# A slot of its own for every step, the short convolution and the layer weights folded into TensorE products, and norms centred by their mean product

## The diff under test

- The order: the rounds go. Each step of each engine has a time in a table; the time of a step of unit n is START[n] + STRETCH[n] times it, and each engine emits all steps of all units sorted by that time. ScalarE loads a function table wherever the next step needs the other one.
- The convolution: VectorE's four multiply-adds over the projected tokens go. Two DMAs copy the normed tokens of a pair, the second a token later, into a tile of 128 partitions, and two accumulated matmuls with weights multiplied by the taps give the convolved projection. ScalarE adds the bias for the product and for the tanh.
- The norms: their mean product multiplies with the centring matrix (identity less mean) and ScalarE copies the centred tokens out of PSUM, where VectorE subtracted the mean.
- Folded weights, made once at the start: g1 and b1 into the first MLP layer, the second MLP layer, the skip and the batch norm's scale into one product with the output projection. The steps yn, skip, xi and Wo go; vh goes from VectorE to ScalarE, and so does mx.
- The experts' b2 term is a matmul into the bank of the final transposes; the first expert's result starts the sum.
- GpSimd takes the product with C for 12 of 16 states, before for 8; its ring of state tiles has 5 places, before 3. The tile of normed tokens has 3 buffers, before 2.

```diff
-PERIOD = 32
+SIZES = [[512, 512], [512, 512], [512, 512], [512, 512]]
 EXP, GELU = "natural_log_exp_and_others", "gelu_and_others"
-TABLE_SLOTS = 8
-FIRST = 18
-POOLED = [s for s in range(NS) if s % 2]
-BLOCK = 1
-BLOCKS = TILES // BLOCK
...
-def schedule():
-    steps = list(FRONT)
-    for p in range(PAIRS):
-        steps += [(at + PAIR_AFTER * p, e, f"{name}{p}") for at, e, name in PAIR]
-    for i in range(TILES):
-        at, pair, state = FIRST + i, i // NS, i % NS
-        burst, place = divmod(i, TABLE_SLOTS)
-        steps += [(FIRST - 2 + TABLE_SLOTS * burst + place / 2, ACTE, f"a{i}")]
-        steps += [(at - 0.3, DVE, f"b{i}"), (at, DVE, f"h{i}"), (at + 0.71, DVE, f"k{i}")]
-        if state in POOLED:
...
+TABLE = {
+    SP: """
...
+    ACTE: """
+        xc:23.1257 lnv:24.4036 rs:24.4169 xn:27.8041 th0:29.8796 cv0:30.6429 bc0:31.7215 ab0:32.1071 ex0:32.2953
+        mx0:32.7453 ln0:33.4092 tz0:35.5453 a0:36.7791 a1:36.9034 a2:37.2041 a3:37.5062 cv1:38.2561 th1:39.9859
+        a4:41.1349 a5:41.7594 a6:41.8077 a7:42.7097 a8:43.6884 a9:45.421 a10:46.096 a11:46.6055 a12:46.9641
+        a13:47.1689 bc1:48.1681 ab1:49.4643 mx1:49.536 ex1:50.2007 ln1:50.4121 a14:51.3638 a15:51.4588 tz1:54.2249
+        a16:56.1115 a17:56.2101 a18:56.2355 a19:56.5333 a20:57.0455 a21:59.9094 a22:60.2124 a23:60.3799 a24:62.7216
+        a25:63.2468 a26:63.9174 a27:65.0503 a28:65.9319 a29:65.9537 a30:65.9937 a31:68.5828 yc:77.4998 vl:79.4913
+        vr:79.6579 gf0:80.3963 gf1:83.9288 gf2:85.7735 gf3:87.3474 tb:89.4876 vh:89.6517 tc:93.6784 tln:94.9333
+        trs:95.004 gexp:98.055 gl0:98.3012 gl1:98.35 gl2:98.8961 gl3:99.0367 gl4:99.1368 gl5:99.5849 gl6:101.7814
+        gl7:101.9156 gl8:103.4116 gl9:103.802 gl10:104.0273 gl11:104.6907 wTev:107.5713 gl12:107.9175 gl13:108.6313
+        gl14:109.1662 gl15:111.7388 gl16:112.276 gl17:113.9003 gl18:115.7704 gl19:117.2289 gl20:117.4456
+        gl21:118.5406 gl22:119.0099 gl23:119.9349 gl24:122.3031 gl25:122.4849 gl26:124.463 gl27:125.3029
+        gl28:126.4229 gl29:127.5095 gl30:127.5856 gl31:127.6376
+    """,
+    DVE: """
+        fold0:-188.9625 fold2:21.4649 xs0:29.0046 w0:32.4938 dtt0:35.4448 zs0:37.1725 u0:38.3933 b0:38.7162
+        b1:38.8024 h0:39.2402 halo:39.2502 g0:39.7839 k0:39.9027 b2:40.3256 h1:40.5933 h2:40.6864 k1:40.6882
...
+START = [-42.28572, -10.02426, 22.11045, 54.02538, 86.0197, 117.8967, 149.77087, 181.67546]
+STRETCH = [1.00379, 1.00173, 0.9995, 0.99991, 0.99894, 1.00001, 1.00152, 1.0014]
...
+def order_of(engine):
+    steps = [(START[un.n] + STRETCH[un.n] * float(entry.split(":")[1]), -un.n, entry.split(":")[0])
+             for entry in TABLE[engine].split() for un in UNITS if un.has(entry.split(":")[0])]
+    return [(UNITS[-n], name) for _, n, name in sorted(steps, key=lambda step: step[:2])]
...
-def round_of(engine):
-    mine = [(at % PERIOD, int(at) // PERIOD, name) for at, e, name in STEPS if e == engine]
-    if engine == ACTE:
-        for at in range(0, PERIOD, TABLE_SLOTS):
-            mine += [(at - 0.01, None, EXP), (at + TABLE_SLOTS / 2 - 0.01, None, GELU)]
-    return [(window, name) for _, window, name in sorted(mine, key=lambda step: step[0])]
...
+def table_set(step):
+    if step[:2] in ("th", "tz", "tb", "gf", "gl"):
+        return GELU
+    if step in ("lnv", "rs", "vl", "vr", "tln", "trs", "gexp") or step[:2] in ("ex", "ln") or step[1:].isdigit():
+        return EXP
+    return None
...
-        xn = sb("xn", HALVES, T)
-        xskip = sb("xskip", HALVES, T)
-        XC = sb("XC", HALVES, PAIRS, HALO + T)
+        xn = sb("xn", XBUFS, HALO + T)
+        taps = sb("taps", PAIRS, HALO + T)
+        wconv = sb("wconv", 2, P)
...
-        NA, NG, NH = 8, 2, 3
+        NA, NG, NH = 8, 2, 5
...
+                elif name in ("T0", "T1"):
+                    pair = int(name[1])
+                    sp.wait_ge(*made(un, "xn"))
+                    if n:
+                        sp.wait_ge(halo_kept, n)
+                    if un.follows(1):
+                        sp.wait_ge(*made(un, f"wx{pair}", 1))
+                    mine = slice(pair * P // PAIRS, (pair + 1) * P // PAIRS)
+                    sp.dma_start(taps[0:P // 2, pair, 0:HALO + w], xn[mine, un.x, 0:HALO + w]).then_inc(taps_in[pair], 16)
+                    sp.dma_start(taps[P // 2:P, pair, 1:HALO + w], xn[mine, un.x, 0:HALO + w - 1]).then_inc(taps_in[pair], 16)
...
-                    nc.tensor.matmul(G0[:, :], m("onesC"), X[:, :], start=True, stop=True).then_inc(on(name), 1)
+                    nc.tensor.matmul(G0[:, 0:w], m("cenC"), X[:, 0:w], start=True, stop=True).then_inc(on(un, name), 1)
...
-                    if pair == 0:
-                        pe.wait_ge(*made(un, "xn"))
-                    else:
+                    pe.wait_ge(taps_in[pair], 32 * (n + 1))
+                    if pair:
                         pe.wait_ge(*made(un, "zs0"))
-                    nc.tensor.matmul(G0[:, :], m("winx")[half, :], xn[half, q, :], start=True, stop=True)\
-                        .then_inc(on(name), 1)
+                    nc.tensor.matmul(G0[:, 0:w], wconv[:, 0, :], taps[:, pair, HALO:HALO + w], start=True, stop=False)
+                    nc.tensor.matmul(G0[:, 0:w], wconv[:, 1, :], taps[:, pair, 1:1 + w], start=False, stop=True)\
...
+                elif name == "fold3":
+                    pe.wait_ge(*made(un, "fc1g"))
+                    for k in range(G):
+                        part = slice(k * DM, (k + 1) * DM)
+                        nc.tensor.matmul(PD[:, k * P:(k + 1) * P], m("fc2T")[part, :], WoS[part, :], start=True, stop=True,
+                                         tile_position=(k * DM, 0)).then_inc(on(un, f"WF{k}"), 1)
+                        pe.wait_ge(*made(un, f"WF{k}"))
+                    nc.tensor.matmul(PU[0][:, 0:1], WoS[:, :], v("bfc2"), start=True, stop=True)
+                    nc.tensor.matmul(PU[0][:, 1:2], m("fc1", rows=DM), v("b1")[0:DM, :], start=True, stop=True)\
+                        .then_inc(on(un, name), 1)
                 elif name[:2] == "xp":
...
+                        pe.wait_ge(*made(un, "yr"))
                         pe.wait_ge(*made(un, "vl"))
+                        if n == 0:
+                            pe.wait_ge(*made(un, "fold4"))
                     else:
...
-                        last = nc.tensor.matmul(G1[:, :], m("fc2", at=k * P, width=P), hf[:, k, :],
-                                                start=k == 0, stop=k == G - 1)
-                    last.then_inc(on(name), 1)
-                elif name == "Wo":
-                    pe.wait_ge(*made(un, "xi"))
-                    nc.tensor.matmul(G1[:, :], m("Wo"), xi, start=True, stop=True).then_inc(on(name), 1)
+                        nc.tensor.matmul(G1[:, 0:w], WF[:, k, :], hf[:, k, 0:w], start=k == 0, stop=False)
+                    nc.tensor.matmul(G1[:, 0:w], skipWo[:, :], xn[:, un.x, HALO:HALO + w], start=False, stop=True)\
+                        .then_inc(on(un, name), 1)
...
-                    nc.tensor.matmul(G1[:, :], m("onesC"), x1[:, q, :], start=True, stop=True).then_inc(on(name), 1)
+                    nc.tensor.matmul(G1[:, 0:w], m("cenC"), x1[:, q, 0:w], start=True, stop=True).then_inc(on(un, name), 1)
...
-                elif name == "b2w":
-                    pe.wait_ge(*made(un, "wTev"))
-                    for s in range(SUB):
-                        last = nc.tensor.matmul(G1[:, s * P:(s + 1) * P], wT[0:E, s * P:(s + 1) * P],
-                                                m("b2", rows=E), start=True, stop=True)
-                    last.then_inc(on(name), 1)
...
                     pe.wait_ge(*made(un, f"cb{E - 1}"))
-                    for s in range(SUB):
-                        last = nc.tensor.transpose(PD[:, s * P:(s + 1) * P], acc[:, q, s * P:(s + 1) * P], m("ident"))
-                    last.then_inc(on(name), 1)
+                    pe.wait_ge(*made(un, "wTev"))
+                    nc.tensor.matmul(PD[:, 0:w], m("b2", rows=E), wT[0:E, q, 0:w], start=True, stop=False)
+                    for s in range(un.sub):
+                        last = nc.tensor.matmul(PD[:, s * P:(s + 1) * P], acc[:, q, s * P:(s + 1) * P], m("ident"),
...
+            act.preload_act_table_set(EXP)
+            loaded = [EXP]
+            def load_set(name):
+                if name and name != loaded[0]:
+                    act.preload_act_table_set(name)
+                    loaded[0] = name
...
+                if name == "xc":
+                    act.wait_ge(*made(un, "mean"))
+                    nc.scalar.copy(xc[:, 0:w], G0[:, 0:w]).then_inc(on(un, name), 1)
...
+                    nc.scalar.activation(cv[:, 0:w], G0[:, 0:w], ACT.Identity, bias=cbh[:, 0:1]).then_inc(on(un, name), 1)
...
+                elif name[:2] == "mx":
+                    act.wait_ge(*made(un, f"dt{pair}"))
+                    if pair:
+                        act.wait_ge(*made(un, "dtt0"))
+                    elif un.follows(1):
```

(178 more changed lines are left out.)

623 lines of the change are left out of this document (305 added, 318 removed), and 3 rows, old and new, of the table STAGES.

## The program it belongs to

```python
# conv block, on _ln_c(x); groups of DM=32 channels, 4 groups, DI=64, NS=16, KC=4
x_norm = layernorm(x_flat, g_norm, b_norm)          # (B, L, 128) -> 4 groups of 32 channels
xz = xs @ W_in.T;  xc, z = split(xz)
xc = silu(causal_depthwise_conv4(xc, W_conv) + b_conv)
x_dbl = xc @ W_xproj.T                              # dt, B, C
dt = softplus(x_dbl[..., :RK] @ W_dt.T + b_dt)
h_t = exp(dt * A) * h_(t-1) + dt * B_t * xc_t       # 16 states for each of 64 x 4 channels
y = sum_n h * C_t + xc * D_par;  y = y * silu(z)
yn = layernorm(y @ W_outp.T, g_norm1, b_norm1)
yn = gelu(yn @ W_fc1.T + b_fc1) @ W_fc2.T + b_fc2
y = silu(batchnorm((yn + skip_scale * xs) @ W_out.T))
x = x + y
# mixture of experts, on _ln_t(tokens): E=8, H=512, two experts of a token weighted
w = softmax of the two largest of (t @ Wg + bg), zero elsewhere
x = t + sum_e w[:, e] * (gelu(t_n @ W1[e] + b1[e]) @ W2[e] + b2[e])
```

## Baseline

| what | value |
|---|---|
| median of 3 runs | 1186.8 us (1183.49 to 1187.37) |
| the profiled execution, its own time | 1188.6 us |
| its span | 1186.8 us |
| mean granted TensorE clock | 0.86 |
| TensorE busy (matmul) | 839.1 us (71%) |
| VectorE busy | 864.8 us (73%) |
| ScalarE busy | 632.3 us (53%) |
| GpSimd busy | 586.8 us (49%) |
| function table loads in the groups | 88, 112.9 us |

### Its profile

The page is one execution under the profiler, slowest core; times in us unless marked ns, Lnnn a source line. Parts: engine busy times, 40 slices in busy tenths (PEclk is TensorE's granted clock), DMA queues, the critical chain, the costliest instruction groups (busy, mean ns, idle before and its releaser), DMA issues. The chain is left out here.

```text
span 1186.8 us, 11520 instructions
## 1 busy us (share of the span) xinstructions
PE 839.1 (71%) x3142; PEld 460.4 (39%) x3142; DVE 864.8 (73%) x1402; ACT 632.3 (53%) x854; POOL 586.8 (49%) x460
## 2 busy tenths in 40 slices
PE   3213146567967788777977788678876887789897
PEld 1000011144434444443434434454444434564565
DVE  2678888898598985898689976898689868831211
ACT  3552645365445565465546566466556454544455
POOL 0365767656455574555565573556556464530000
PEclk9999998588687878878878878788978868899999
DMA  4664555344433553354433563354433543200000
GB/s 191 223 189 126 187 152 178 119 164 134 127 115 105 182 150 113 110 158 148 134 131 113 158 176 97 111 166 123 151 129 122 167 151 108 88 1 1 10 1 9
DMA packets 79104, 148.79 MB, mean 125 GB/s; under 512 B 9024, under 2 KB 9024, under 8 KB 78656
## 3 DMA queue, kind: packets, MB, share of 16 engines
q1 hardware_dynamic: 79040, 148.06, 39.6%
HBM read 143.83 MB, written 4.19 MB: 125 GB/s over the span
## 5 line engine op out<-in xcount | busy, mean ns | idle before, releaser
L639 ACT ACTIVATE hm<-PU,vec 128x512 f32<-128x512 f32 x256 | 175.3, 687 | 285.8 <-PE PU L477 284.4
L495 PEld LDWEIGHTS PD<-W,hm 128*128 128x128 f32 x2048 | 267.6, 203 | 124.2 <-issue 124.2
L477 PE MATMUL PU<-tn,W 128*128 128x512 f32 x512 | 305.5, 711 | 1.9 <-ACT hm L639 1.7
L495 PE MATMUL PD<-W,hm 128*128 128x128 f32 x2048 | 276.6, 289 | 36.8 <-DVE acc L963 36.8
L672 POOL TENSOR_TENSOR h<-h,CR 128x512 f32<-128x512 f32 x128 | 168.3, 1315 | 141.5 <-DVE S L837 90.0
L586 ACT ACTIVATE a<-dt,vec,negA 128x512 f32<-128x512 f32 x256 | 190.9, 801 | 11.4 <-DVE h L855 6.7
L681 POOL TENSOR_TENSOR yacc<-yacc,g 128x512 f32<-128x512 f32 x112 | 146.9, 1312 | 80.4 <-DVE g L877 74.5
L837 DVE TENSOR_TENSOR S<-U,BR 128x512 f32<-128x512 f32 x256 | 174.2, 680 | 1.5
L963 DVE SCALAR_TENSOR_TENSOR acc<-PD,wts,acc 128x128 f32<-128x128 f32 x256 | 71.5, 341 | 141.6 <-PE PD L495 141.6
L681 POOL TENSOR_TENSOR yacc<-yacc,h 128x512 f32<-128x512 f32 x128 | 168.8, 1319 | 9.5
L477 PEld LDWEIGHTS PU<-tn,W 128*128 128x128 f32 x512 | 100.5, 224 | 141.4 <-issue 92.2
(11 more groups left out here) (116 smaller groups left out, 864.3 us busy)
## 6 DMA issues: line engine op xcount, KB each, us to landing
BR<-rows SPq DMA_DIRECT2D x256, 256.0 KB, 4.1
CR<-rows SPq DMA_DIRECT2D x256, 256.0 KB, 3.9
W<-in_w SPq DMA_DIRECT2D x2, 2048.0 KB, 12.6
X<-in_x SPq DMA_DIRECT2D x8, 256.0 KB, 4.6
rows<-bc SPq DMA_DIRECT2D x16, 128.0 KB, 2.4
x<-in_x SPq DMA_DIRECT2D x8, 256.0 KB, 4.1
out<-acc SPq DMA_DIRECT2D x8, 256.0 KB, 3.6
mat<-in_mats SPq DMA_DIRECT2D x1, 1156.0 KB, 5.5
```

Of the source, the lines that this page charges most:

```text
L477: nc.tensor.matmul(PU[i % 2][:, :], W1[:, e, c * P:(c + 1) * P], tn[:, q, :], start=True, stop=True)\
L495: last = nc.tensor.matmul(PD[:, s * P:(s + 1) * P], hm[:, (FC * e + c) % NM, s * P:(s + 1) * P], W2[:, FC * e + c, :], start=c == 0, stop= ...
L639: nc.scalar.activation(hm[:, i % NM, :], PU[i % 2][:, :], ACT.Gelu, bias=v("eb1", i))\
```

## A guess before measuring

The prediction took TensorE to become the fullest engine, with steady units of about 118 us: 85 us saved over six and a half units and 10 us from the first two, 1187 - 95 = 1092 us, between 1035 and 1155.

## Timing with the edit

Change in run time: -24.6%.

The changed kernel takes 895.6 us (890.3 to 896.1) against 1186.9 us: 0.754 of the time before, 95% interval 0.751 to 0.757. The profiled execution took 895.1 us, its span is 893.3 us. A difference of under some 40 us between single runs is to be read with that spread in mind.

A forecast was written before the change was run, and what follows sets the result against it.

The forecast's parts named there:

- the work of TensorE: In each steady unit, TensorE's work stays near 107 us, which makes it the fullest engine.
- The share: In a steady unit, TensorE is busy a little over nine tenths, so the unit takes about 118 us, 13 us less.
- VectorE's work: In each unit, VectorE loses 15.5 us (124 us in all: 42.3, 43 and 38) and falls to about 93 us.
- GpSimd was to gain 84 us: In the products with C, GpSimd gains 64 of 1.315 us, 10.5 us a unit, and goes to 84.
- ScalarE was to rise by 10 to 12 us a unit: In each unit, more function table changes at 1.283 us each raise ScalarE to about 91 us.
- The 16 changes of table a unit: In ScalarE's new order, some 16 function table changes a unit where the rounds had 8, at 1.283 us each.
- The idle shares of before: In the overlapped part, VectorE is busy 124.5 and TensorE 117.3 of 150 us; the rest is engines waiting for each other.
- The tail: At the end of the kernel, 127 us of TensorE at 0.98 clock stays.
- The way to the other side: In steady units, GELUs behind table loads and exponentials, one tenth more idle, about 1215 us; chance of slower 0.12.

## Afterwards

### Why the prediction was wrong

It forecast the direction rightly and missed the size by a factor of three: 1092 us forecast, 895.6 measured, 1186.9 before.

The main cause of the gain is the new order of the steps in the engines' in-order lists. With all the new arithmetic and every step back at its slot in the old rounds the kernel took 1157.7 us. So undoing the order gives back 262 of 291 us. The relief of VectorE counts only on top of it. Under the old slots it is worth at most 1186.9 - 1157.7 = 29 us, and 19 us against the kernel before on the same chip. Under the new order, putting 127 us of VectorE work back cost 119 us (1014.8 us).

The step that failed is the work of TensorE: it was to stay near 107 us a unit, which made TensorE the fullest engine and, at a little over nine tenths busy, gave a unit every 118 us. The share came as forecast, the work did not. Between 400 and 700 us of the changed kernel TensorE is busy 93% (280 of 300 us), but with units 91.8 us apart that is 86 us a unit and not 107. In the middle of the kernel before it was 101 us a unit (236 of 300 us, units 128.2 us apart). The matmuls did not become fewer, there are 3172 records and before 3142. They became faster: the mean one of the first expert layer took 613 ns where it had taken 711, with the granted clock in the middle at 1.00 where it was 0.84. The order alone does this. The same 3172 matmuls under the old slots kept TensorE busy for 836.8 us, 105 a unit and close to the forecast; under the new order it was 742.8 us, 93 a unit over the whole run. So the prediction took as fixed work what was partly the price of the waits, since TensorE's clock is low where it idles much: with extra matmuls put into its waits in the kernel before, the other matmuls fell from 835 to 775 us.

The other steps:

- VectorE's work was to fall by 124 us to about 93 us a unit. It fell by 137 us, to 91. The sum counted seven 128x512 passes a unit that go, beside the three multiply-adds of the convolution and the products with C. There are nine (the convolution's first pass and mx for each of the two pairs, xc, xi, vh, tc and the copy that started the experts' sum), 49 us in their groups and not 38.
- GpSimd was to gain 84 us, it gained 82. ScalarE was to rise by 10 to 12 us a unit and rose by 51.5 us in all, 6.4 a unit. The 16 changes of table a unit came (127 in eight units), but the rounds before had 88 in all, 11 a unit and not 8, as the filling and the end take rounds too.
- The idle shares of before, 17% of VectorE and 22% of TensorE in the middle, were to be trimmed only as far as TensorE's work allowed. They were mostly the cost of the order. Between 240 and 1000 us of the kernel before VectorE waited 129 us, once for 10.38 us in front of a step that reads a product that TensorE had not finished, with scan steps behind it that do not use it. Between 240 and 770 us of the changed kernel it waits 14 us. Units follow every 91.8 us, as VectorE's 91 us of work allow, and VectorE, not TensorE, is the fullest engine, at 97% of the middle.
- The tail was to stay. From the last output projection to the end it fell from 136 to 117 us.
- The way to the other side, more table loads and more mutual waiting, did not come. In rounds, turns of ScalarE half as long with the neighbouring steps moved to suit them, 127 table loads instead of 71, took the time from 1157.7 to 1101.9 us, though the loads took 72 us more of ScalarE.

Of the order's 262 us, 56 belong to these finer turns and the steps moved with them. 44 more are won by moving the expert sums, the output projection with the three steps behind it, the final transposes and a load in the same rounds, most of them further from their producers (1057.7 us). And in the new order, only moving VectorE's eight expert sums of a unit 1.5 of 32 slots forward in its list lost 33 us (928.6 us); VectorE's wait for them in the overlapped part rose from 0.7 to 34 us. Each of the three is one run, so the sizes are rough. The last is the cleanest: nothing but the place of eight steps differs, and the time lost is the wait gained. A step ahead of its input costs the whole list. The other 162 us, from 1057.7 to 895.6, are the rest of the order, all other steps at once; which of them weigh most was not separated.

TensorE's clock is not the cause by itself, as far as it was tried: in the kernel before, with one tile moved to free a bank, 115 us of useless matmuls raised the granted clock in the middle from 0.82 to 0.91, and the time was 1217 us against 1221 without them. A gain by the clock that the extra matmuls themselves took back is not excluded. When VectorE had its work back under the new order, the clock was 0.93 to 0.95 and VectorE still bound the kernel. So the higher clock came with the denser order, and in the changed kernel it keeps TensorE's 93 us a unit in reach of VectorE's 91. At the 105 us that the same matmuls took under the old slots TensorE would have bound it; that is an estimate from the busy times, not a run.

### What to carry to other kernels

When four engines are each busy 50 to 73% and wait for each other, the floor to count from is the work of the fullest engine in a unit (here 91 us), and the distance from it to the spacing of two units (124.8 us with the same arithmetic under the old slots, 91.8 under the new ones) is the price of the order: ask for every wait of the fullest engine what stands ready behind it in its list. Do not take TensorE's busy time as fixed work when its granted clock is under 1.00: the same matmuls took 837 us in one order and 743 in the other. Place each step of an in-order list at the time when its input is ready, and count a more frequent table load against the waits that it ends. Taking work from the fullest engine pays only when it is really full: 127 us of its work were worth 119 us at 97% busy, and 104 us of it (864.8 to 760.9) at most 29 us in the old slots, where it was busy 83% before.

### What the runs showed of the hardware that was not expected

The clock column of a profile can mislead at the start. In the kernel before, the first 190 us read 1.00, but the matmul pairs there last 2.07 us, as they do later where the column reads 0.50; at 1.00 in the middle a pair lasts 1.02. The last two lines are the windows around the third and the fourth pair, with the clock behind the five busy times:

```profile
40.45 2.07 PE L385 MATMUL G<-xn,mat 64*128 64x512 f32 x2 [3.27 <-DVE zs L797]
58.23 1.94 PE L395 MATMUL G<-xs,mat 128*64 128x512 f32 x2 [15.71 <-DVE xs L791]
...
443.36 2.08 PE L477 MATMUL PU<-tn,W 128*128 128x512 f32 x2
455.81 1.02 PE L477 MATMUL PU<-tn,W 128*128 128x512 f32 x2
...
440.00:445.00 5.00, 5.00 (x6) 1.00 (x4) 4.91 (x7) 1.52 (x3) 3.88 (x4) 0.50 0.82 216
455.00:460.00 5.00, 5.00 (x25) 3.26 (x24) 2.59 (x3) 2.05 (x3) 0.00 (x0) 1.00 0.16 39
```

So TensorE ran at the lower of its two levels, 1.2 GHz, in the filling, with idle stretches of up to 23 us between its products. The Trainium skill, page "TensorE: Matmul & The Clock Gate", section "What's actually happening", says that the default state is the throttled one and activity releases it. The trace agrees: pairs of 2.07 us in the sparse filling, 1.02 us in the dense middle. The mean clock of a whole run holds this reading too. In four runs of the changed kernel it was 0.91, 0.91, 0.92 and 0.96, and the time 890 to 896 us did not follow it.

With U in SBUF instead of PSUM, nothing else changed, the kernel before took 1221 us (four runs, 1219 to 1227). On the same chip it had taken 1150 to 1189 us: the one tile cost 40 us against the median, 67 us against the two quickest runs (ratio 1.058, interval 1.049 to 1.068). The products U x B took 891 ns on average instead of 680, and GpSimd's busy time rose from 587 to 630 us:

```profile
L838 DVE TENSOR_TENSOR S<-U,BR x256: 665/694/1761, 40.9 to 1075.0; 128x512 f32<-128x512 f32 x128
```

The median of 694 ns is near the old mean and the longest is 1761: some products are held long and at least half of them are hardly slowed. The Trainium skill, page "SBUF — State Buffer", section "SBUF: two separate sides", says that a VectorE operation with two SBUF inputs and a GpSimd operation that reads SBUF lock each other out for the whole instruction. The three numbers agree with that; no run here took GpSimd's work away to show it alone.
